# A two-layer graph kernel: the product with W0 is taken before the neighbour sum instead of after it

**Trace summary.** One profiled execution on the slowest core, in us unless ns is written; L12 is line 12 of the kernel. 1 busy time (PEld: TensorE's weight loads), 2 busy tenths in 40 slices (PEclk: granted clock), 3 DMA queues, 4 the chain that ended last, 5 costly groups with the idle time before them and its releaser, 6 DMA issues.

```text
span 966.3 us, 17714 instructions
## 1 busy us (share of the span) xinstructions
PE 935.0 (97%) x4442; PEld 778.2 (81%) x4442; DVE 705.8 (73%) x1491; ACT 681.7 (71%) x1273; POOL 507.5 (53%) x671
## 2 busy tenths in 40 slices
PE   4799999999999999999999999999999999999996
PEld 3678888888888887888888888888888888888885
DVE  5488899889899773577667757847757766775784
ACT  6676676666663767867877777787686787777773
POOL 1234344444444565565555656555656655565655
PEclk9999999999999999999999999999999999999998
DMA  9899999898886135363454334243434243433322
GB/s 331 286 344 325 347 301 269 274 285 257 282 260 205 55 128 183 142 232 106 152 198 139 118 133 133 100 150 103 152 115 146 103 154 107 141 114 136 130 92 71
DMA packets 54042, 176.37 MB, mean 183 GB/s; under 512 B 6354, under 2 KB 20466, under 8 KB 45170
## 3 DMA queue, kind: packets, MB, share of 16 engines
q1 hardware_dynamic: 54002, 175.94, 54.5%
HBM read 159.12 MB, written 16.79 MB: 182 GB/s over the span
## 4 chain that ended last, share of the span: by engine, by line
PE 84%; DMA 4%; DVE 3%; issue 3%; POOL 2%; SPq 2%; ACT 1%; POOLq 0%; DVEq 0%; ACTq 0%
PE bank L1263 20%; PE bank L1357 11%; PE bank L1356 11%; PE bank L1376 11%; PE bank L1373 11%; PE bank L1372 11%; PE bank L1390 4%; DMA raw<-in_adj_dram 4%; PE bank L1252 2%; PE bank L1279 1%; SPq L354 1%; POOL elo L572 1%; PE bank L1271 1%; PE bank L1282 1%; SPq L348 1%
## 5 line engine op out<-in xcount | busy, mean ns | idle before, releaser
L572 POOL TENSOR_TENSOR elo<-em,ehi 128x512 fp32r<-128x512 f32 x256 | 338.0, 1321 | 253.7 <-ACT ehi L750 253.7
L1011 DVE SCALAR_TENSOR_TENSOR em<-bank,qsr,af 128x512 f32<-128x512 f32 x256 | 191.2, 749 | 174.1 <-ACT bank L741 169.3
L1263 PE MATMUL bank<-X,af 128*128 128x512 f32 x1024 | 252.9, 401 | 4.9 <-DVE X L860 4.4
L1263 PEld LDWEIGHTS bank<-X,af 128*128 128x128 f32 x1024 | 190.4, 191 | 43.7 <-issue 4.7
L737 ACT ACTIVATE af<-adjw 128x512 fp32r (+1 forms) x256 | 161.2, 630 | 85.8 <-PE bank L1357 83.2
L1372 PE MATMUL bank<-ehi,xs 128*128 128x512 f32 x512 | 199.6, 390 | 1.5 <-ACT ehi L750 1.5
L1356 PE MATMUL bank<-af,xs 128*128 128x512 f32 x512 | 200.0, 391 | 0.2 <-DMA xs<-x_parts 0.2
L1357 PE MATMUL bank<-af,xs 128*128 128x512 f32 x512 | 199.5, 390 | 0.0
L1373 PE MATMUL bank<-ehi,xs 128*128 128x512 f32 x512 | 199.4, 389 | 0.0
L741 ACT ACTIVATE bank<-slB,nsr 128x512 f32 (+1 forms) x256 | 173.0, 676 | 7.3 <-DVE em L1011 7.3
L750 ACT CAST ehi<-em 128x512 fp32r<-128x512 f32 x256 | 155.1, 606 | 6.7 <-DVE em L1011 6.7
(11 more groups left out here) (144 smaller groups left out, 1036.0 us busy)
## 6 DMA issues: line engine op xcount, KB each, us to landing
raw<-in_adj_dram SPq DMA_DIRECT2D x128, 512.0 KB, 5.2
xs<-x_parts SPq DMA_DIRECT2D x64, 1024.0 KB, 4.9
x_parts<-x1p SPq DMA_DIRECT2D x32, 256.0 KB, 5.3
xe<-x_parts SPq DMA_DIRECT2D x32, 256.0 KB, 4.0
X_in<-in_x_dram SPq DMA_DIRECT2D x8, 512.0 KB, 8.7
xres<-in_x_dram SPq DMA_DIRECT2D x32, 128.0 KB, 3.7
adj_spill<-adjw SPq DMA_DIRECT2D x2, 2048.0 KB, 7.9
adjw<-adj_spill SPq DMA_DIRECT2D x2, 2048.0 KB, 9.3
```

The source lines that it names most:

```text
L572: pool.tensor_tensor(elo[:, k % EH_SLOTS, :], em[:, k % EM_SLOTS, :], ehi[:, k % EH_SLOTS, :].bitcast(F32), ALU.subtract).then_inc(s_elo, 1)
L1011: dve.scalar_tensor_tensor(out=em[:, k % EM_SLOTS, :], in0=e1x[0 if first else k % 2][:, :], scalar=qsr[:, col:col + 1], in1=af[:, k % AF_ ...
L1263: ins = pe.matmul(bank[i][:, :], af0[:, unit, j * P:(j + 1) * P], X[:, unit * JU + j, :], start=(unit == 0 and j == 0), stop=(unit == UNIT ...
```

**Starting point.**

- time, median of 3 runs: 967.88 us (966.46 to 969.52)
- profiled execution: its own time, its span: 968.12 us, 966.3 us
- TensorE matmul busy: 935.0 us (97%), clock granted 0.995
- VectorE, ScalarE, GpSimd busy: 705.8, 681.7, 507.5 us
- HBM read, written: 159.12 MB, 16.79 MB
- ScalarE copy of 128x512 out of PSUM (L647): 579 ns
- ScalarE conversion of a quarter, 128x1024 (L641): 1059 ns
- VectorE expansion, 128x1024 (L885): 691 ns
- GpSimd subtraction of 128x512 (L572): 1321 ns

**Computes.**

```python
deg = max(sum(adj != 0, axis=-1), 1)
# layer 0
a_norm = deg^-0.5 * (adj + I) * deg^-0.5          # one factor a row: 1/deg
pooled = a_norm @ x + x
x1     = layernorm(x + relu(pooled @ W0 + b0))
# layer 1 (two gated branches over the same adj)
h      = x1 @ Wsa
e      = where(adj != 0, exp(-leaky_relu(s_left[:, None] + s_right[None, :], 0.01)), 0)
x_a    = (e / (sum(e) + 1e-5)) @ h
x_b    = adj @ (x1 @ Wg) + bg
out    = layernorm(x1 + sigmoid(attn_a * x_a + attn_b * x_b))
```

**Modification.** A new opening stage transposes x (all 32 tiles, two at a time), splits the transposed x and W0 into high and low parts, multiplies them in three terms (high x high, high x low, low x high), and stores the product z = x W0 in `X` as a high and a low part. The neighbour sums then run over z; the own row's term (1 + 1/deg) z + b0 is made on GpSimd (`own_z`), and VectorE adds it to the scaled sums (`combined`). The transpose and the product of each pooled tile go away, and the layernorm stands two rounds behind the loads instead of three. The loads are in another order: x first, W0 behind the first part of x, the quarters of the first tile of adj between the parts of x. In block 0 the late work of the first layer and the late tables stand at other steps (LATE_STEP 20 becomes 13, with two waits at steps 17 and 19; SL_STEP 18 becomes 11).

```diff
-TILE0 = 10
-AGGR0 = 5
+TILE0 = 8
+AGGR0 = 3
+LEAD = 2
+XT_SLOTS = 3
...
-        LATE_STEP = (NG - 2) * PACK - 4
+        LATE_STEP = 13
...
-        SL_STEP = 18
+        SL_STEP = 11
...
# sync: order of the first loads
-            raw_in(0, 0)
             for T in range(NG):
                 sp.dma_start(X_in[:, T * PACK:(T + 1) * PACK, D:2 * D], ...)
-                if T == 1:
+                if T == 0:
                     sp.dma_start(W0_in[:, :, D:2 * D], ...)
+                if 1 <= T <= 4:
+                    raw_quarter(0, 0, T - 1)
...
# gpsimd
+            def own_z(m, t):
+                i = t % 2
...
+                z = X[:, bass.ds(tile_of(m), 1), :].rearrange("p a n -> p (a n)").bitcast(F32)
+                pool.tensor_tensor(pre[:, i, :], z[:, 0:D], z[:, D:2 * D], ALU.add).then_inc(s_self, 1)
...
+                pool.tensor_scalar(pre[:, i, :], pre[:, i, :], rdeg[:, t, 1:2], 0.0, ALU.mult, ALU.add)\
+                    .then_inc(s_self, 1)
...
+                pool.tensor_tensor(pre[:, i, :], pre[:, i, :], b0B[:, :], ALU.add).then_inc(s_pre, 1)
...
# scalar
-            def own_x(m, t): ...
-            def pooled_high(m): ...
+            def x_high(q):
+                act.wait_ge(s_xt, q + 1)
+                after(act, s_z, q - XT_SLOTS + 1)
+                act.copy(xT_hi[:, q % XT_SLOTS, :], xT_ps[q % XT_SLOTS][:, :]).then_inc(s_xth, 1)
+            def z_high(q):
+                act.wait_ge(s_z, q + 1)
+                act.copy(X[:, 2 * q:2 * q + 2, 0:D], z_ps[q % 2][:, :]...).then_inc(s_hi, 1)
...
+            x_high(0)
+            act.wait_ge(s_w, 16)
+            act.copy(W0s[:, :, 0:D], W0_in[:, :, D:2 * D]).then_inc(s_w0h, 1)
+            x_high(1)
+            for q in range(NQ):
+                if q + LEAD < NQ:
+                    x_high(q + LEAD)
+                z_high(q)
+                if q in (2, 4, 5, 7):
+                    to_bytes(0, 0, (2, 4, 5, 7).index(q))
+                if q in (9, 10, 13, 14):
+                    to_bytes(1, 1, (9, 10, 13, 14).index(q))
+                if q in (11, 12):
+                    copy_words(0, slot_of(0), 0, q - 11)
...
# vector
-            def pooled(m, t): ...
-            def pooled_low(m): ...
-            def relu(m, t): ...
+            def x_low(q): ...      # xT_lo = xT_ps - xT_hi
+            def z_low(q): ...      # X low = z_ps - X high
+            def combined(m, t):
+                c, ui, own, sums = m * TILE0, u[:, :], pre[:, t % 2, :], bank[t % 2]
+                dve.wait_ge(s_mm, UNITS * m + UNITS)
+                dve.wait_ge(s_pre, m + 1)
+                after(dve, s_dots, m)
+                dve.scalar_tensor_tensor(out=ui, in0=sums[:, D:2 * D], scalar=rdeg[:, t, 0:1], in1=own, ...)
...
+                dve.scalar_tensor_tensor(out=ui, in0=sums[:, 0:D], scalar=rdeg[:, t, 0:1], in1=ui, ...)
                 dve.wait_ge(s_in[t], 4 * (m - t) + 16)
                 dve.scalar_tensor_tensor(out=ui, in0=ui, scalar=0.0, in1=xres[:, t, :],
                                          op0=ALU.max, op1=ALU.add).then_inc(s_c0, 1)
...
# tensor
                 if isinstance(m, int) and m == 0:
-                    pe.wait_ge(s_lo, (unit + 1) * JU // PACK)
+                    pe.wait_ge(s_lo, NQ if unit == UNITS - 1 else NQ - 1)
...
-            def turn_pooled(m, i): ...      # 2 transposes of 128x128
-            def product(m): ...             # 2 matmuls of 512 columns, 2 of 256
+            def turn_x(q):
+                if q % 2 == 0:
+                    pe.wait_ge(s_xin[q // 2], 16)
+                after(pe, s_xtl, q - XT_SLOTS + 1)
...                                          # 4 transposes of 128x128
+            def project(q):
+                i = q % XT_SLOTS
+                if q == 0:
+                    pe.wait_ge(s_w0l, 1)
+                pe.wait_ge(s_xtl, q + 1)
+                after(pe, s_lo, q - 1)
+                for a in range(2):
+                    for c in range(KC):
+                        at = slice(a * D + c * P, a * D + (c + 1) * P)
+                        for left, right in ((xT_hi, 0), (xT_hi, D), (xT_lo, 0)):
+                            ins = pe.matmul(z_ps[q % 2][:, a * D:(a + 1) * D], left[:, i, at],
+                                            W0s[:, c, right:right + D], ...)
+                ins.then_inc(s_z, 1)
+            for q in range(LEAD):
+                turn_x(q)
+            for q in range(NQ):
+                if q + LEAD < NQ:
+                    turn_x(q + LEAD)
+                project(q)
+                if q in (8, 9):
+                    turn(0, 0, q - 8)
...
+            tile(1, 1)
+            tile(2, 0)
+            tile(3, 1)
```

More of the change, by code:

```diff
@@ L109, in two_layer_graph_kernel @@
         af0, a_af0, _ = sb("af0", [P, UNITS, JU * P], F32R)
-        W0s, a_W0s, _ = sb("W0s", [P, KC, 2 * D], F32R)
-        W0_in, _, _ = sb("W0_in", [P, KC, 2 * D], F32, at=a_W0s)
+        xT_hi, _, at = sb("xT_hi", [P, XT_SLOTS, 2 * D], F32R, at=a_adjw)
+        xT_lo, _, at = sb("xT_lo", [P, XT_SLOTS, 2 * D], F32R, at=at)
+        W0_in, _, _ = sb("W0_in", [P, KC, 2 * D], F32, at=at)
+        W0s, _, at = sb("W0s", [P, KC, 2 * D], F32R, at=at)
+        assert at <= a_adjw + NG * CHUNK * mybir.dt.size(F32)
         xres = keep("xres", [P, 4, D], F32)
-        pl = keep("pl", [P, D], F32)
-        pT_hi = keep("pT_hi", [P, D], F32R)
-        pT_lo = keep("pT_lo", [P, D], F32R)
+        pre = keep("pre", [P, 2, D], F32)
         u = keep("u", [P, D], F32)
@@ L198, in two_layer_graph_kernel @@
         s_xin = [sem(f"s_xin{i}") for i in range(NG)]
+        s_vb = sem("s_vb")
+        s_xt = sem("s_xt")
+        s_xth = sem("s_xth")
+        s_xtl = sem("s_xtl")
+        s_w0h = sem("s_w0h")
+        s_w0l = sem("s_w0l")
+        s_z = sem("s_z")
+        s_self = sem("s_self")
+        s_pre = sem("s_pre")
         s_hi = sem("s_hi")
@@ L342, in _, with raw_quarter, vectors_in @@
         def _(sp):
+            def raw_quarter(m, t, q):
+                after(sp, s_conv, 4 * m + q - 3)
+                past(sp)
+                sp.dma_start(raw[:, q, :], adj[rows_of(tile_of(m), t), q * QUARTER:(q + 1) * QUARTER])\
+                    .then_inc(s_raw[q], 16)
             def raw_in(m, t):
                 for q in range(4):
[L346 to L349, removed]
-            raw_in(0, 0)
+                    raw_quarter(m, t, q)
+            def vectors_in(done, pairs):
+                for dst, src in pairs:
+                    sp.dma_start(dst, src).then_inc(done, 16)
             for T in range(NG):
@@ L444, in _ @@
             xs_in(1, 1)
-            for m in range(NT + 1, NT + 4):
+            for m in range(NT + 1, NT + 3):
                 stream(m, m % TPB)
             xs_in(2, 2)
+            stream(NT + 3, 3)
+            xs_in(3, 3)
             stream(NT + 4, 0)
-            xs_in(3, 3)
             xs_in(4, 4)
-            stream(NT + 5, 1)
             xs_in(5, 5)
@@ L540, in norm_scale @@
                 pool.tensor_tensor(rstd[:, i:i + 1], vare[:, i:i + 1], consts[:, 0:1], ALU.pow).then_inc(done, 1)
+            def own_z(m, t):
+                i = t % 2
+                if isinstance(m, int) and m == 0:
+                    pool.wait_ge(s_lo, NQ)
+                    pool.wait_ge(s_vb, 16 * 5)
+                after(pool, s_pl, 2 * (m - 1))
+                z = X[:, bass.ds(tile_of(m), 1), :].rearrange("p a n -> p (a n)").bitcast(F32)
+                past(pool)
+                pool.tensor_tensor(pre[:, i, :], z[:, 0:D], z[:, D:2 * D], ALU.add).then_inc(s_self, 1)
+                pool.wait_ge(s_self, 2 * m + 1)
+                pool.wait_ge(s_rdeg, 5 * m + 5)
+                past(pool)
+                pool.tensor_scalar(pre[:, i, :], pre[:, i, :], rdeg[:, t, 1:2], 0.0, ALU.mult, ALU.add)\
+                    .then_inc(s_self, 1)
+                pool.wait_ge(s_self, 2 * m + 2)
+                pool.tensor_tensor(pre[:, i, :], pre[:, i, :], b0B[:, :], ALU.add).then_inc(s_pre, 1)
             def fix(m, i):
@@ L553, in tile @@
             def tile(m, t):
-                if there(m - 4) and there(m - 1):
-                    fix(m - 4, t % 2)
                 if there(m):
                     degrees(m, t)
-                if there(m - 3):
-                    norm_scale((t - 3) % 2, s_c0, TILE0 * (m - 3) + AGGR0, s_rstd0, m - 3)
+                if there(m - 2):
+                    norm_scale(t % 2, s_c0, TILE0 * (m - 2) + AGGR0, s_rstd0, m - 2)
+                if there(m):
+                    own_z(m, t)
+                if there(m - 2):
+                    fix(m - 2, t % 2)
             for m in range((SPILL + 1) * TPB):
@@ L582, in _ @@
                 low(k, k)
[L583 to L586, removed]
+                if k == 5:
+                    norm_scale(1, s_c0, TILE0 * (NT - 1) + AGGR0, s_rstd0, NT - 1)
+                if k == 9:
+                    fix(NT - 1, 1)
                 if k == 20:
@@ L670, in tile @@
                     to_bytes(m, t, 1)
```

(186 more changed lines are left out.)

114 lines of the change are left out of this document (26 added, 88 removed).

**Estimate beforehand.** TensorE was taken as the bound: the first layer, 261 us of sums and transposes from 42 us plus 6 us allowance, ends 11.5 us earlier; block 0 gains 0.5 us. Forecast 956 us, between 947 and 967 us.

**After the run.** New time over old: 1.0126, so slower.

The changed kernel takes 980.7 us (978.71 to 981.13, 4 runs) beside 967.65 us before: 13 us more, ratio 1.0126 with a 95% interval of 1.0113 to 1.014. It is 1.3% slower, clear of the noise, where 956 us was forecast.

A forecast was written before the change was run, and what follows sets the result against it.

The forecast's parts named there:

- What bounds the stage, and what TensorE saves: First layer: TensorE bounds at 9.2 us a row tile; the pooled tile's transpose and product, 0.83 us, go on 32 tiles.
- its four terms: TensorE's row tile: adjacency transposes 0.79 us, 32 summing matmuls 7.4 us, pooled tile's transpose 0.14 us, its W0 product 0.69 us.
- the 0.115 us of a matmul of 256 columns: New opening stage: each of a tile pair's 12 matmuls takes 0.115 us, as in the old product.
- The opening: Before the sums: 16 tile pairs at 1.8 us, 29 us in all; first sum starts at 42 us instead of 16 us.
- The rival that I had named as the strongest: Opening: TensorE half idle, clock low, 3.6 us a pair, first sum at 65 us, kernel 978 us; any slowdown given 0.09.
- A tile then costs 8.2 us: First layer: without the pooled tile's transpose and product, each row tile takes 8.2 us instead of 9.2 us.
- The DMA allowance of 6 us: First layer: DMA limits and two spills add 6 us, so the layer ends near 309 us instead of 303 us.
- 309 GB/s as full: First layer's DMA: full at about 309 GB/s, from 278 GB/s at 0.90 busy; 8.2 us tiles need 304 GB/s.
- Block 0: Second layer's first block: one product leaves and the table wait may shrink, a gain of about 0.5 us.

**Why the prediction was wrong.**

The changed kernel takes 980.7 us beside 967.65 us before, where 956 us was forecast, with 947 to 967 us as its range. The main cause is the own row's term, three passes of 128x256 a tile that the change puts on GpSimd: with these passes cut to one column, so that this term is left out of the result, and nothing else changed, the kernel took 949.3 us. That is 31.4 us less, and under the old kernel. As these passes stand, VectorE needs 9.2 us a tile where TensorE needs 8.2 us, so TensorE's saving is not seen.

- **What bounds the stage, and what TensorE saves.** The forecast took TensorE as the bound, 9.2 us a tile before, of which 0.83 us (transpose and product of the pooled tile) would go. The 8.2 us came true as TensorE's own time: behind the opening the first six tiles took it, and with the own row's passes one column wide all of them did. The working had small slips that did not matter: its four terms come to 9.0 us and not 9.2, the tile that was read held a transpose of 0.1 us that most tiles lack (9.1 us is their period, so that 0.96 us went), and the 0.115 us of a matmul of 256 columns stands in no row of the first group, though the trace has it (two from 157.25 to 157.48 us).
- **The opening.** 1.8 us a pair of tiles and the first sum at 42 us were forecast. A pair took 1.87 us at full clock and the first sum started at 43.5 us. The rival that I had named as the strongest, an opening half idle at a low clock that delays the first sum to 65 us, did not happen, though its 978 us is close to the measured time. That is a coincidence, as the time was lost elsewhere. Only the first pair and a half ran slowly, with matmuls 0.21 instead of 0.12 us apart up to 14 us.
- **The step that failed: "A tile then costs 8.2 us".** It took TensorE's cost for the tile's, let TensorE remain the bound and looked at DMA alone as a competitor. The work that the change adds on GpSimd, and VectorE's loop with it, were not costed. In the changed kernel VectorE needs 9.2 us a tile: it drops three passes of 0.42 us, but three others grow from 0.41, 0.35 and 0.48 to 0.82, 0.54 and 0.95 us while GpSimd's passes run, and 0.71 us of waiting for the inverse standard deviation, which GpSimd makes from the moments for the layernorm, lies open, since the pass that filled that time left with the product. So the layer ended at 330.5 us, where 309 us was forecast and 320.7 us was measured before.
- **Which of the two costs does what.** With the GpSimd passes one column wide, VectorE's period was 8.19 us, about 1.07 us less, and TensorE no longer waited; 31.4 us (27.8 of the 31.8 us between the profiled executions lie in the layer). With the moments (mean and variance) put ahead of VectorE's first expansion, so that two expansions fill the wait, the kernel took 967.15 us, 13.5 us less, with the slow passes still there. The two were not tried together; TensorE's own 8.2 us would leave the second nothing to gain in the layer.
- **Not merely a matter of order.** With the same GpSimd passes moved behind the fix-up (the two small GpSimd passes that follow a tile's normalisation), the three VectorE passes were fast again, but one expansion took 1.22 instead of 0.69 us and the inverse deviation came later: 977.4 us. With the moments first as well it was 978.4 us: GpSimd's queue, 7.1 us from the fix-up to the inverse deviation, and VectorE's 1.7 us behind it then closed a loop of 9.1 us. That the term costs as much as it does on GpSimd is shown by the run with one column; what it would cost on another engine was not tried.
- **The DMA allowance of 6 us.** It was not needed. With the passes one column wide the layer took 259 us, where 261 us was forecast without the allowance. I had taken 309 GB/s as full from 278 GB/s at a share of 0.90; with the tile at 8.2 us the stage moved 313 GB/s at 0.93, with no wait of TensorE in it. The share of busy time did not scale with the rate, and the trace before could have told: from 48 to 72 us it has 347 GB/s.
- **Block 0.** A gain of 0.5 us was forecast; it took 3.3 us more. The product left (0.8 us) and the late waits did shrink: the three steps around them took 10.0 us before, where 6.8 us is the pace of the block, and none of these waits is left. But the first steps now stand behind the whole normalisation of tile 30 on VectorE: TensorE idles 4.6 us and then runs 12 matmuls in 5.6 us instead of 2.8 us at the lower clock. With these steps early on VectorE alone the idle time moved to the product with the low part (979.9 us), as GpSimd's queue stood at the fix-up of that tile. With the fix-up later too, the kernel took 976.6 us, 4.1 us less, and idle time and slow matmuls still cost 4.3 of 7.4 us. The late tables were not put back alone, so their share rests on the two traces.

The Trainium skill (SBUF — State Buffer, section "SBUF: two separate sides") says that VectorE, in a two-port mode or with two inputs in SBUF, and GpSimd share one pair of SBUF ports as an exclusive lock, which the instruction that starts first keeps to its end. The trace agrees that the later one is held: the pass that starts 0.06 us behind GpSimd's 0.73 us pass takes 0.82 instead of 0.41 us and ends 0.15 us behind it. It does not show a block of the whole length, since the pass lost 0.41 us where 0.67 us of the other were still to run.

**What to carry to other kernels.**

When a change moves work off the bounding engine, cost the loop of every other engine with its new passes in place, and not only the bound's own sum: here VectorE was busy for 109 of 120 us already. That GpSimd is half idle does not make a pass on it free: see which VectorE passes it will lie under, and what stands behind it in GpSimd's own queue. And when a pass is removed, look at which round trip it used to cover.

**What the runs showed of the hardware.**

- Expansions and normalising passes of VectorE and passes of GpSimd in SBUF hold each other up, in both directions. Behind GpSimd's start an expansion of 128x1024 took 1.22 instead of 0.69 us; behind VectorE's start a GpSimd pass of a single column took 0.71 instead of 0.19 us. So the delay goes by what the other pass still has to run, and not by the width of one's own: 0.53 and 0.52 us here, where 0.66 us of the other were left, and 0.41, 0.19 and 0.47 us for the three normalising passes, where 0.67, 0.40 and 0.66 us were left.
- VectorE's pass that gathers the statistics for the moments (L942, one input of 128x256 in SBUF) held nobody up: a GpSimd pass of a single column that started 0.09 us behind it took 0.19 us (with the moments ahead of the first expansion and the own row's passes moved, at 154.82 us).
- VectorE passes that take one operand from PSUM stayed at 0.47 and 0.48 us under GpSimd passes of 0.62 and 0.74 us (with the own row's passes behind the fix-up, from 151.37 us on).
- In block 0 the first normalising pass took 1.35 us (changed kernel, 348.14 us) and 1.43 us (with the fix-up later, 332.86 us) instead of 0.41 us when it met GpSimd's subtraction of 128x512 (1.3 us).
